# Queries projected from the transposed input with 1/std applied to it, in a fused attention and mixture-of-experts kernel

### What does this kernel compute?

```python
def _layernorm(x): return (x - mean(x)) / sqrt(var(x) + 1e-5)      # over the last axis
# x, ctx: (64 sequences, 128 tokens, 256); 16 heads of 16; 8 experts, 2 for each token, F = 512
q, k, v = _layernorm(x) @ Wq + bq, ctx @ Wk + bk, ctx @ Wv + bv
x = x + softmax(q k^T / 4) v @ Wo + bo
h = _layernorm(x)
w, e = top_k(softmax(h @ router), 2);  w = softmax(w)
x = x + sum_k w_k * (silu(h @ gate[e_k]) * (h @ up[e_k])) @ down[e_k]
```

### What was edited?

The normed rows of groups 1 to 15 are no longer made or swapped. Their queries come from `xT`: the mean is taken out of the columns of Wq once (`sum_wq` and one operation of VectorE, in sequence 1), and GpSimd multiplies `xT` by 1/std of each token (`scale_xT`, into `xnT`). For that, 1/std of a group is stored to memory and read back to all partitions (`store_rstd`, `repeat_rstd`), into a part of the tile that held the normed rows. Group 0 is as before. `xT` is loaded a group ahead, and the router's product with it, its copy, its swap and what VectorE adds to it stand at `b` = 1 and 2 of the group before. The block ends with no drain of GpSimd's DMA ring. The waits follow these moves.

```diff
-        block = ctx.enter_context(nc.Block())
+        block = ctx.enter_context(nc.Block(no_gpsimd_drain=True))
...
+            def store_rstd(g):                                  # sync engine's queue
+                sp.wait_ge(s_rstd, g + 1)
+                sp.dma_start(rstd_rows[g].rearrange("(t b) -> t b", b=GROUP), rstd[:],
+                             allow_slow_non_contiguous=True).then_inc(s_rstd_out, 16)
+
+            def repeat_rstd(g):
+                sp.wait_ge(s_rstd_out, g * 16)
+                wait(sp, s_scaled, g - 1)
+                sp.wait_ge(s_xt1, 2)
+                sp.dma_start(rstd_rep, rstd_rows[g].partition_broadcast(P)).then_inc(s_rstd_rep, 16)
...
+                    if b == 0 and nxt and g > 0:
+                        store_rstd(g + 1)
+                    if i == 1:
+                        load_xT(1)
                     if 0 < i < SEQS - 1:
                         spread_keys(i + 1)
                     if 0 < i < SEQS - 1:
                         spread_queries(i + 1)
+                    if b == 0 and nxt and g > 0:
+                        repeat_rstd(g + 1)
+                        load_xT(g + 1)
+                    if i == 1:
+                        store_rstd(1)
+                        repeat_rstd(1)
...
-                    if b == 1 and g + 1 < GROUPS:
-                        load_xT(g + 1)
                     if b == 2 and far:
-                        wait(sp, s_norm, g + 2)
+                        wait(sp, s_ln, (g + 2) * LN_STEPS)
...
+            def scale_xT(g):                                    # GpSimd, at b == 1, after root2
+                pool.wait_ge(s_piece, g * 4)
+                pool.wait_ge(s_xT, (g + 1) * 16)
+                pool.wait_ge(s_rstd_rep, g * 16)
+                nc.gpsimd.tensor_tensor(xnT[:].rearrange("p c (b t) -> p c b t", t=TOK), xT_sb[:].rearrange("p c (b t) -> p c b t", t=TOK),
+                                        rstd_rep.rearrange("p (t b) -> p b t", b=GROUP).unsqueeze(1).broadcast_to([P, DC, GROUP, TOK]),
+                                        ALU.mult).then_inc(s_scaled, 1)
...
+            def sum_wq(bank):                                   # TensorE, in sequence 1
+                product(bank[:, 0:D], [(ones_f, wq_sb[:, c, :]) for c in range(DC)]).then_inc(s_wq_sum, 1)
+
             def queries(g, m, bank):
-                wait(pe, s_xt1c, g * 2 + 2)
+                wait(pe, s_scaled, g)
+                pe.wait_ge(s_wq_centred, 1)
...
+                    if b == 2 and nxt:
+                        swap_logits(g + 1, other_bank(i, 3)[:, P:2 * P])
...
                     if i == 1:
-                        norm_swapped(1, 0, other_bank(i, 0))
-                        wait(pe, s_less, i * 2 + 2)
-                        wait(pe, s_x_logits, 1)
-                        norm_swapped(1, 1, other_bank(i, 3))
-                    if b < 2 and nxt and g > 0:
-                        wait(pe, s_less, i * 2 + 2)
-                        if b == 1:
-                            wait(pe, s_x_logits, g + 1)
-                        norm_swapped(g + 1, b, other_bank(i, 3))
+                        sum_wq(other_bank(i, 0))
...
-                    if b == 0 and core:
+                    if i == 0:
+                        route_logits(0, other_bank(i, 2))
+                    if b == 1 and nxt:
                         wait(pe, s_turn, i)
-                        route_logits(g, other_bank(i, 2))
+                        route_logits(g + 1, other_bank(i, 2))
...
-                    if b == 0 and nxt and g > 0:                # ScalarE
-                        first_norm(g + 1, (0, 1))
...
-                    if b == 0 and nxt and g > 0:
-                        first_norm(g + 1, (2, 3))
...
-                    if b < 2 and nxt and g > 0:
-                        copy_normed(g + 1, b, other_bank(i, 3))
...
-                    if b == 0 and core and g > 0 and g < GROUPS - 1:    # VectorE
-                        first_shift(g + 1)
...
-                    if b == 1 and core:
-                        keep_x_logits(g, u, other_bank(i, 3)[:, P:2 * P])
+                    if b == 2 and nxt:
+                        keep_x_logits(g + 1, 1 - u, other_bank(i, 3)[:, P:2 * P])
...
-                        first_shift(1)
+                    if i == 1:
+                        dve.wait_ge(s_wq_sum, 1)
+                        nc.vector.scalar_tensor_tensor(wq_sb[:], other_bank(i, 0)[:, 0:D].unsqueeze(1).broadcast_to([P, DC, D]), -1.0 / D,
+                                                       wq_sb[:], ALU.mult, ALU.add).then_inc(s_wq_centred, 1)
```

More of the change, by code:

```diff
@@ L84, in moe_attention @@
         sorted_x = nc.dram_tensor("sorted_x", (SORTED_ROWS, ROW), fp32, kind="Internal").ap()
+        rstd_rows = nc.dram_tensor("rstd_rows", (GROUPS, TOK * GROUP), fp32, kind="Internal").ap()
         wq_sb, wk_sb, wv_sb = (sb(n, [P, DC, D]) for n in ("wq_sb", "wk_sb", "wv_sb"))
@@ L114, in moe_attention @@
         xnT = sb("xnT", [P, DC, GROUP * TOK])
+        rstd_rep = xn[:, 2:4].rearrange("p s d -> p (s d)")
         qT, kT = (sb(n, [P, 2, GROUP, DC, TOK]) for n in ("qT", "kT"))
@@ L217, in moe_attention @@
         s_xt1, s_xt1c = sem("normed_swapped"), sem("normedT_ready")
+        s_rstd_out, s_rstd_rep, s_scaled = (sem(n) for n in ("rstd_rows_stored", "rstd_repeated", "xT_scaled"))
+        s_wq_sum, s_wq_centred = sem("wq_columns_summed"), sem("wq_centred")
         s_piece, s_piece_c = sem("keys_queries_product"), sem("keys_queries_ready")
@@ L315, in spread_queries @@
                 spread(i, 1, qT, s_qh)
+            def store_rstd(g):
[4 more added lines that the diff above has]
+                sp.wait_ge(s_rstd_out, g * 16)
+                wait(sp, s_scaled, g - 1)
+                sp.wait_ge(s_xt1, 2)
+                sp.dma_start(rstd_rep, rstd_rows[g].partition_broadcast(P)).then_inc(s_rstd_rep, 16)
             def store_x1(g):
@@ L347, in stage_a @@
                     i = g * GROUP + b
+                    nxt = g + 1 < GROUPS
+                    if b == 0 and nxt and g > 0:
+                        store_rstd(g + 1)
+                    if i == 1:
+                        load_xT(1)
                     if 0 < i < SEQS - 1:
@@ L373, in _ @@
                 wait_rows(sp, g)
-            sp.wait_ge(s_xt1, GROUPS * 2)
+            sp.wait_ge(s_xt1, 2)
             def load_unit(n, u):
@@ L449, in keep_x @@
             def keep_x(g, u):
-                wait(pool, s_norm, g + 1)
+                if g == 0:
+                    wait(pool, s_norm, 1)
                 if not isinstance(g, int) or g > 1:
@@ L489, in stage_a @@
                         root2(g - 1)
+                    if b == 1 and nxt:
+                        scale_xT(g + 1)
                     if b == 3 and far:
@@ L675, in stage_a @@
                         pe.wait_ge(s_xt1c, 2)
-                    if b == 1 and core:
-                        wait(pe, s_logitTc, g + 1)
                     if b == 2 and nxt:
-                        wait(pe, s_xt1c, (g + 1) * 2 + 2)
+                        wait(pe, s_logitTc, g + 2)
+                    if i == 1:
+                        wait(pe, s_logitTc, 1)
+                    if i == 2:
+                        pe.wait_ge(s_wq_centred, 1)
                     if i > 0:
@@ L686, in stage_a @@
                         pe.wait_ge(s_wo_wide, 1)
-                    if b == 2 and core:
-                        wait(pe, s_x_logits, g + 1)
+                    if i == 2:
+                        wait(pe, s_x_logits, 1)
+                    if b == 3 and nxt:
+                        wait(pe, s_x_logits, g + 2)
                     if b == 0 and g >= 3:
@@ L692, in stage_a @@
                         wait(pe, s_table, 1)
-                    if b == 1 and nxt and i != 1:
-                        wait(pe, s_xt1c, (g + 1) * 2 + 1)
                     scores(i)
@@ L714, in stage_a @@
                     swap_max(i, other_bank(i, 3))
-                    if b == 1 and core:
-                        swap_logits(g, other_bank(i, 3)[:, P:2 * P])
+                    if i == 1:
+                        swap_logits(0, other_bank(i, 3)[:, P:2 * P])
+                    if b == 2 and nxt:
+                        swap_logits(g + 1, other_bank(i, 3)[:, P:2 * P])
                     if i == 1:
@@ L897, in copy_logitsT @@
                 wait(act, s_logitT, g + 1)
+                wait(act, s_logit, g)
                 nc.scalar.activation(logitsT[:], bank[:, 0:TOK], ACT.Copy).then_inc(s_logitTc, 1)
@@ L969, in stage_a @@
                         copy_values(i + 1, other_bank(i, 1))
-                    if i == 1:
-                        copy_normed(1, 0, other_bank(i, 0))
-                        copy_normed(1, 1, other_bank(i, 3))
-                    if b < 2 and nxt and g > 0:
-                        copy_normed(g + 1, b, other_bank(i, 3))
-                    if b == 0 and core:
-                        copy_logitsT(g, other_bank(i, 2))
```

(20 more changed lines are left out.)

### Where does the old version spend its time?

How to read it: one execution, slowest core, us unless ns; L and a number is a source line. 1 busy time by engine, 2 the same in 40 slices (tenths; PEclk the granted TensorE clock), 3 DMA queues, 4 the chain that set the end, 5 groups by cost and what they waited for, 6 DMA issues and landing times.

```text
span 1221.9 us, 30322 instructions
## 1 busy us (share of the span) xinstructions
PE 1191.9 (98%) x10994; PEld 975.7 (80%) x10995; DVE 652.7 (53%) x1814; ACT 544.7 (45%) x896; POOL 425.5 (35%) x356
## 2 busy tenths in 40 slices
PE   7999999999999999899999999999999999999996
PEld 6677767777777676788888888888888888888995
DVE  3678878888888888744552222222222222222332
ACT  3566656666666665555322222222222222223442
POOL 3211434444444443235555333333333322222332
PEclk9999999999999999999999999999999999999999
DMA  5545556555555443444444433333333333333432
GB/s 157 156 140 142 177 170 175 174 175 176 177 174 179 140 142 102 103 75 89 77 77 77 61 52 52 52 52 52 52 50 50 52 51 50 51 52 40 58 48 32
DMA packets 176432, 121.07 MB, mean 99 GB/s; under 512 B 103840, under 2 KB 159392, under 8 KB 176320
## 3 DMA queue, kind: packets, MB, share of 16 engines
q1 hardware_dynamic: 148832, 81.41, 27.1%
q0 software_dynamic: 26400, 37.09, 17.4%
q10 hardware_dynamic: 1088, 1.05, 0.2%
HBM read 57.24 MB, written 45.46 MB: 84 GB/s over the span
## 4 chain that ended last, share of the span: by engine, by line
PE 93%; DVE 3%; DMA 2%; issue 1%; ACT 0%; SPq 0%; POOL 0%; POOLq 0%; DVEq 0%
PE banks L566 75%; PE banks L595 5%; PE banks L609 5%; PE banks L620 4%; DMA heads<-qT 2%; PE banks L601 1%; DVE row_max L1091 1%; PE banks L572 1%; PE banks L649 1%; DMA out<-x_sb,token 1%; SPq L309 0%; PE banks L750 0%; ACT qT L911 0%; DVE att_rows L1104 0%; DVE q_less L1098 0%
## 5 line engine op out<-in xcount | busy, mean ns | idle before, releaser
L513 POOL DMA_INDIRECT out<-x_sb,token x135 | 210.7, 1561 | 414.7 <-DVE x_sb L1442 348.0
L929 ACT ACTIVATE qT<-banks 128x1024 f32<-128x1024 f32 (+1 forms) x75 | 70.4, 939 | 462.5 <-PE banks L566 462.5
L1436 DVE TENSOR_TENSOR heads<-qT,banks 128x1024 f32<-128x1024 f32 (+1 forms) x75 | 83.6, 1115 | 340.1 <-PE banks L566 340.1
L566 PE MATMUL banks<-down_sb,heads 128*128 x1080 | 245.5, 379 | 0.9 <-DVE heads L1436 0.9
L566 PE MATMUL banks<-xnT,kT 128*128 128x256 f32 (+1 forms) x1216 | 242.8, 357 | 0.6 <-DVE xnT L1321 0.6
L566 PE MATMUL banks<-xnT,probs 128*128 128x256 f32 (+1 forms) x1184 | 238.4, 359 | 0.0
L566 PEld LDWEIGHTS banks<-xnT,kT 128*128 128x128 f32 x1216 | 212.1, 190 | 25.9 <-issue 0.7
L566 PEld LDWEIGHTS banks<-xnT,probs 128*128 128x128 f32 x1184 | 208.4, 190 | 25.1
L566 PEld LDWEIGHTS banks<-down_sb,heads 128*128 128x128 f32 x1080 | 204.0, 190 | 28.2 <-issue 1.1
L462 POOL DMA_INDIRECT sorted_x<-xn,slots_now x128 | 125.3, 979 | 235.7 <-PE banks L620 82.6
L1091 DVE TENSOR_REDUCE row_max<-banks 128x16 f32<-128x2048 f32 x64 | 146.5, 2290 | 25.4 <-PE banks L595 24.9
(11 more groups left out here) (187 smaller groups left out, 1240.8 us busy)
## 6 DMA issues: line engine op xcount, KB each, us to landing
xn<-sorted_x SPq DMA_DIRECT2D x240, 64.0 KB
x_sb<-in_x SPq DMA_DIRECT2D x16, 512.0 KB, 3.9
ctxT_sb<-in_ctx SPq DMA_DIRECT2D x16, 512.0 KB
heads<-kT SPq DMA_DIRECT2D x128, 64.0 KB, 2.4
heads<-qT SPq DMA_DIRECT2D x128, 64.0 KB
xT_sb<-in_xT SPq DMA_DIRECT2D x16, 512.0 KB, 5.3
out<-x SPq DMA_DIRECT2D x16, 512.0 KB, 3.6
gate_sb<-_L_ffn_kernel_gating_EDF SPq DMA_DIRECT2D x8, 512.0 KB
```

What stands on the lines that cost most here:

```text
L513: pool.indirect_dma_start(out=out[:, :], out_offset=bass.IndirectOffsetOnAxis(ap=token[:, v, h:h + 1], axis=0), in_=ys[:, 2 * u + h, :], i ...
L566: last = nc.tensor.matmul(dst, lhsT, rhs, start=(i == 0), stop=(i == len(pairs) - 1))
L929: nc.scalar.activation(gatedT[:, 0:w * F], all_banks[:, 1024 * place:1024 * place + w * F], ACT.Silu).then_inc(s_silu, 1)
L1436: nc.vector.tensor_tensor(fusedT[:, u, 0:w * F], gatedT[:, 0:w * F], gate_up[:, 1024:1024 + w * F], ALU.mult).then_inc(s_fuse, 1)
```

### How long did it take before?

| | |
|---|---|
| time, median of 3 runs (lowest to highest) | 1220.46 us (1219.6 to 1222.76) |
| the profiled execution: its own time / its span | 1223.66 / 1221.9 us |
| TensorE matmul, busy | 1191.9 us (98%) |
| TensorE weight load, busy (overlaps the matmuls) | 975.7 us (80%) |
| VectorE, busy | 652.7 us (53%) |
| ScalarE, busy | 544.7 us (45%) |
| GpSimd, busy | 425.5 us (35%) |
| TensorE's share of the chain that ended last | 93% |
| granted TensorE clock, mean | 0.995 |

### What did the forecast say?

TensorE was taken to bound the attention stage, VectorE close behind in a group's first sequence. From 1220.5 us, 5 us came off for the groups and 1.5 us for the end: 1214 us, range 1206 to 1221 us.

### Faster or slower?

Change in run time: +2.1%.

The changed kernel takes 1246.8 us (median of 4 runs, 1244.55 to 1250.9) beside 1221.24 us for the kernel before: a ratio of 1.0213, with a 95% interval of 1.0182 to 1.0244. The change made the kernel slower by 2.1%, 25.6 us. The profiled execution took 1250.9 us, its span is 1249.1 us (before 1221.9).

A forecast was written before the change was run, and what follows sets the result against it.

The forecast's parts named there:

- the sum: Whole kernel: 1220.5 us less 5 for the groups and 1.5 for the end, 1214 us.
- 2 us to spare: GpSimd's multiply behind its root: product ready near 313.4 us, before the queries start at 315.53 us.
- the same argument: A group's first sequence: VectorE's full programme of routing steps lets the maxima come forward by only some 0.4 us.
- The stated way to the slower side: GpSimd's multiply, strided factor: over 5 us, queries wait 0.7 us a group, later work slips; 1235 us; slower: 0.11.
- The gain in the groups: Swaps removed from TensorE in 15 groups, router product moved: 0.35 us a group kept, 5 us in all.
- The end: End of the kernel: loses most of a queue piece of 1.77 us, counted as 1.5 us.
- The start: Before group 1's queries: saved VectorE wait against 1/std's trip through memory; even, or 1 us worse.
- VectorE's saved wait: Start of the kernel: VectorE no longer waits for the root, worth some 1.5 us.

### Why was the prediction wrong?

The prediction was 1214 us, 6.5 us faster than the kernel before; the kernel became 25.6 us slower, at 1246.8 us. The main cause of the measured outcome is the 128x1024 multiply that the change gives to GpSimd, not for its own length but for where it stands: beside VectorE's routing operations in the second sequence of each group. (A group is four of the 64 sequences; the routing operations choose the experts of earlier rows.) With the multiply cut to 128x8 and all else of the change kept, the kernel took 1213.7 us beside 1224.34 (ratio 0.9915); with only the multiply added to the kernel before, 1267.37 us (ratio 1.0355); with the full multiply held back by 2.1 us, until VectorE is at the row maxima, 1221.24 us beside 1221.29.

**The multiply was priced by its deadline alone.** This is the step that failed: the multiply stands in the sum at nothing. The prediction asked when the product would be ready (near 313.4 us of the trace before, the queries starting at 315.53) and counted 2 us to spare. It did not ask what VectorE would be doing meanwhile, though the same argument had just said that VectorE had a full programme of routing steps and set the pace. In each of the 14 groups between the first and the last, one routing operation with two operands in SBUF took 2.35 to 2.93 us and not 0.15 or 0.19, and ended within 0.06 us of the multiply's end. The two operations that this befell in 13 of them took 37.4 us in all for 4.4 us. The reduction (0.19 us) and the row maxima (2.29 us) ran beside the multiply at their usual length. The GpSimd addition of 2.38 us from which the multiply was costed gave no warning, since in the kernel before it starts at 313.12 us, beside the row maxima of 312.87 to 315.15 us. The Trainium skill, "SBUF — State Buffer", section "Who interferes with whom", states that a VectorE instruction with two SBUF inputs contends with a GpSimd instruction that reads SBUF, and that the ports they share are an exclusive lock. By that rule, the held operations agree, and so do the reduction and the maxima that were not held. Three rows do not, and there the measurement decides. In one group a routing operation with two operands in SBUF started 0.04 us behind the multiply, ran in its usual time (0.15 us), and the next one was held. With the transfers of 1/std taken out, a VectorE operation recorded as starting 0.14 us before the multiply (34.35 and 34.49 us) was held all the same, 3.32 us for 0.42, though by its record it was there first. And GpSimd's root of 128x4 elements (1.04 us), which reads two operands from SBUF too, held nothing: a VectorE operation with two operands in SBUF ran beside it in its usual 0.42 us all 29 times in the kernel before.

**The second loss, the clock, was in no term.** TensorE's wait behind the late maxima, for which it does not wait at that place in the kernel before, grew to 1.9 to 2.3 us in seven groups. In one of them its granted clock was 1.00 during the wait and then 0.60 and 0.50, that is, the 1.2 GHz level, and four matmuls of the queries took 3.31 us for 1.88. In 6 of the 14 groups the time from the third sequence's maxima to the fourth's rose from 6.6 to 8.2 us. That is about 10 us of the 29.8 us that the 14 groups lost; the rest, about 20 us, is the longer step before it. With eight idle matmuls put into the wait, the 8.2 us steps were gone and the mean clock was 0.999, at 1240.67 us. That the lower clock makes those steps long is shown by the granted clock and the slower matmuls in them. That filling the wait prevents it rests on three groups of one trace, as only those would have been at risk there. The Trainium skill, "TensorE: Matmul & The Clock Gate", "Part 1: The HAM clock gate", says that the lower clock is the default and activity lifts it. The filled wait agrees: the granted clock was 1.00 in all three groups, in the fill and in the 2 us behind it.

**The stated way to the slower side was the wrong one.** It was a multiply of over 5 us, twice the addition's time because of the stride, and so late for the queries: 1235 us. Twice 2.38 us is 4.8, which would be late by 0.2 us and not by 0.7. The multiply took 2.86 us, and outside the first group the queries did not wait for it. So the side was named, with a time 12 us short, but not the mechanism.

**The gain in the groups was near in size and elsewhere than forecast.** With the multiply cut down, groups 1 to 14 took 30.13 us in place of 30.37, 0.24 us each where 0.35 was forecast. The forecast had the maxima of a group's second sequence come forward by some 0.4 us, and nothing gained behind them. In fact that step stayed at 8.2 us, the next one fell from 7.7 to 7.1 us in half of the groups, and the one behind it rose from 6.6 to 7.0. So VectorE does set the pace in a group's first sequence, as argued, but that the sum came near is in part luck. The last group gained 2.3 us, which no term had; as it was also 1.6 us shorter in the kernel before with only the multiply added, most of this need not come from the change.

**The end was priced too low.** The missing drain was counted with 1.5 us of a queue piece of 1.77 us. The stretch from the start of the last indirect transfer to the end of the span shrank by 4.0 us, from 8.3 to 4.3, and the missing drain alone gave a ratio of 0.9951 (0.9933 to 0.997). The chain showed a piece of the drain, not that whole stretch.

**The start was worse than even.** VectorE's saved wait was set against the trip of 1/std to memory and back. In the changed kernel GpSimd waited 5.9 us for the factor, TensorE 2.4 us for the product with a slow clock behind it, and the first group took 36.0 us for 32.6. The trip alone did not cost that: with the multiply cut down and the trip kept, the first group took 32.1 us. It is the trip with a multiply of 2.85 us behind it. With the multiply held back until the row maxima, the first group took 36.0 us too, 4.0 of the 8.6 us by which that kernel is behind the one with the multiply cut down; most of the rest is 0.3 us in each of the other groups. Not tried: a kernel with both the later start and an early factor for the first group.

### What carries over to other kernels?

Work given to GpSimd is priced twice: by when its result is needed, and by what VectorE runs beside it. Look in the timeline for VectorE operations with two SBUF operands in that stretch, count the first of them that a large GpSimd instruction meets as waiting to the end of the GpSimd instruction if VectorE sets the pace there, and start the GpSimd work beside reductions or operations that read PSUM instead; here one added wait was worth about 25 us. And where TensorE is nearly full, a wait of 2 us may cost nearly as much again through its clock (1.6 us here, in 6 groups of 14), so look at the granted clock of the stretch behind every new wait.

### What did the runs show of the hardware?

- In the changed kernel a VectorE operation of 128x32 elements took 2.91 us beside a GpSimd multiply of 2.84 us that started 0.02 us after the record of the operation begins; where the multiply was 128x8 (0.20 us), the same operation took 0.26 us. A held operation is recorded as busy, not as idle, so the list of VectorE's waits shows nothing of it; the operation's length does.
- Recorded starts did not tell which of the two gives way. In the changed kernel a routing operation recorded 0.02 us ahead of the multiply was held in one group (295.46 and 295.48 us), and one recorded 0.01 us ahead ran in its usual 0.15 us in another (329.15 and 329.16).
- Not every GpSimd instruction with two operands in SBUF holds VectorE. In the kernel before, this operation started inside GpSimd's root of 309.96 to 311.00 us and took its usual time:

```profile
310.15 0.42 DVE L1112 TENSOR_TENSOR attn<-att_rows,inv_sum 128x256 f32<-128x256 f32 x1
```

- GpSimd's multiply with a strided and repeated factor took 2.86 us for 128x1024 elements (median of 15), its addition of the same size 2.36 to 2.38 us.
- In the changed kernel the maxima of a group's third sequence came 9.9 us after those of its second in seven groups, with a TensorE wait of 1.92 to 2.31 us, and the lower clock followed in six; with the transfers of 1/std taken out it was three of three. Steps of 9.3 us, with waits of 0.54 to 1.72 us, were followed by it in none of five. But in the kernel before with the multiply added, a wait of 2.83 us in group 2 was not followed by it, and one of 1.95 us in group 3 was. So the length of the wait alone does not tell, and what does wasn't found.
- Without the drain, a block whose last work is an indirect transfer ended 4.0 us earlier.
